# Ternary feed-forward: order of the inverse roots, of the weight copies and of the turns on TensorE

**Profiler page.** One profiled execution on the slowest core, in us unless ns is written; L12 is line 12 of the kernel. 1 busy time (PEld: TensorE's weight loads), 2 busy tenths in 40 slices (PEclk: granted clock), 3 DMA queues, 4 the chain that ended last, 5 costly groups with the idle time before them and its releaser, 6 DMA issues. The chain is left out here.

```text
span 1148.1 us, 27932 instructions
## 1 busy us (share of the span) xinstructions
PE 997.9 (87%) x9252; PEld 817.2 (71%) x9262; DVE 877.1 (76%) x2497; ACT 727.8 (63%) x2783; POOL 281.5 (25%) x517
## 2 busy tenths in 40 slices
PE   3899977577999976778999978999998997889997
PEld 3788855246777754556777758999998886667775
DVE  4799988886888865985777765656665798789996
ACT  2788777578888866985777754112211445579995
POOL 2354450011222225332322210000000131433331
PEclk8999999778999996998999998999999999899999
DMA  7440000000000000005221000000000000000000
GB/s 232 112 138 14 19 1 1 1 12 14 15 14 14 10 2 1 0 0 128 85 79 55 14 2 1 0 0 0 0 1 19 20 29 10 1 16 14 14 14 20
DMA packets 45565, 32.16 MB, mean 28 GB/s; under 512 B 17448, under 2 KB 44720, under 8 KB 45488
## 3 DMA queue, kind: packets, MB, share of 16 engines
q1 hardware_dynamic: 45488, 31.20, 9.3%
HBM read 22.80 MB, written 2.10 MB: 22 GB/s over the span
## 5 line engine op out<-in xcount | busy, mean ns | idle before, releaser
L836 ACT ACTIVATE L1a_pr<-L1a_scores,L1a_nm 128x128 f32<-128x128 f32 x256 | 93.0, 417 | 4.4 <-DVE L1a_nm L913 3.7
L836 ACT ACTIVATE L2a_pr<-L2a_scores,L2a_nm 128x128 f32<-128x128 f32 x256 | 90.9, 392 | 5.8 <-DVE L2a_nm L913 5.8
L836 ACT ACTIVATE L0a_pr<-L0a_scores,L0a_nm 128x128 f32<-128x128 f32 x256 | 90.9, 394 | 1.9 <-DVE L0a_nm L913 1.9
L836 ACT ACTIVATION_READ_ACCUMULATOR L1a_pr<-L1a_scores,L1a_nm 128x1 f32 x256 | 65.2, 255 | 0.0
L913 DVE TENSOR_REDUCE L2a_nm<-L2a_scores 128x4 f32<-128x512 f32 x64 | 42.3, 684 | 24.8 <-PE L2a_scores L682 24.8
L2075 PE MATMUL L2f_inner<-L2f_taT,L2f_loraBT 128*128 128x128 f32 x512 | 59.7, 275 | 0.9 <-DVE L2f_hs L2227 0.9
L2147 ACT COPY L2f_xTb<-L2f_xT 128x256 f32<-128x256 f32 x16 | 6.3, 409 | 84.5 <-PE L2f_inner L2064 84.5
L2064 PEld LDWEIGHTS L2f_inner<-L2f_xTb,L2f_wiT 128*128 128x128 f32 x512 | 58.3, 192 | 1.5 <-ACT L2f_loraBT L2031 1.2
L2064 PE MATMUL L2f_inner<-L2f_xTb,L2f_wiT 128*128 128x128 f32 x512 | 58.6, 275 | 0.9 <-ACT L2f_loraBT L2031 0.9
L836 ACT ACTIVATION_READ_ACCUMULATOR L0a_pr<-L0a_scores,L0a_nm 128x1 f32 x256 | 59.3, 232 | 0.0
L2075 PEld LDWEIGHTS L2f_inner<-L2f_taT,L2f_loraBT 128*128 128x128 f32 x512 | 58.4, 192 | 1.1 <-issue 1.1
(11 more groups left out here) (623 smaller groups left out, 3145.6 us busy)
## 6 DMA issues: line engine op xcount, KB each, us to landing
setup_ctx_nat<-in_ctx SPq DMA_DIRECT2D x4, 512.0 KB, 5.6
x_all<-in_x SPq DMA_DIRECT2D x1, 2048.0 KB, 12.5
L0a_ctxT<-ctxT_all SPq DMA_DIRECT2D x16, 128.0 KB, 2.0
L_ffn_w_w<-in_L_ffn_w SPq DMA_DIRECT2D x2, 1024.0 KB, 6.8
L1a_ctxT<-ctxT_all SPq DMA_DIRECT2D x16, 128.0 KB, 2.0
L2a_ctxT<-ctxT_all SPq DMA_DIRECT2D x16, 128.0 KB, 2.0
L3a_mem<-in_ctx SPq DMA_DIRECT2D x16, 128.0 KB, 2.0
out<-x_all SPq DMA_DIRECT2D x16, 128.0 KB, 1.7
```

The source lines that it names most:

```text
L836: ex = act.activation(pr[q.s][:, j, h, :], S[j][:, h * P:h * P + P], ACT.Exp, bias=nm[q.s][:, j, h:h + 1], scale=-1.0, accum_out=ls[q.s][: ...
```

**Starting point.**

| | us |
|---|---|
| median of 3 runs (1153.43 to 1157.97) | 1155.95 |
| the profiled execution's own time | 1149.81 |
| its span in the profile | 1148.1 |
| PE busy | 997.9 |
| DVE busy | 877.1 |
| ACT busy | 727.8 |
| POOL busy | 281.5 |

**Reference program.**

```python
def _L1_ffn_ref(x, w1, b1, w2, b2):
    def rmsnorm(x):
        return x * jax.lax.rsqrt(jnp.mean(x * x, axis=-1, keepdims=True) + 1e-5)
    def act_quant(x):
        scale = 127.0 / jnp.clip(jnp.max(jnp.abs(x), axis=-1, keepdims=True), 1e-5)
        return jnp.clip(jnp.round(x * scale), -128.0, 127.0) / scale   # straight-through terms left out
    def weight_quant(w):
        scale = 1.0 / jnp.clip(jnp.mean(jnp.abs(w)), 1e-5)
        return jnp.clip(jnp.round(w * scale), -1.0, 1.0) / scale
    def bitlinear(x, w, b):
        return jnp.einsum('bsd,fd->bsf', act_quant(rmsnorm(x)), weight_quant(w)) + b
    h = jax.nn.gelu(bitlinear(x, w1, b1), approximate=False)
    return bitlinear(h, w2, b2)

x = x + _L1_ffn_ref(_layernorm(x, axis=-1), L1_ffn_w1, L1_ffn_b1, L1_ffn_w2, L1_ffn_b2)
```

**Modification.** The attention ahead of the feed-forward ends with a load of the GELU table in place of the square root's, and the feed-forward has no table load of its own at its start. GpSimd splits pair 1's factors right after pair 1's roots; the roots of the other 14 sequences come behind that split, around the first addition of `b2`. VectorE takes the other sequences' statistics later too. The ten lots go through six banks in place of eight; ScalarE copies six of them ahead of pair 1 and two of `w2`'s behind pair 1's scaling, VectorE copies the last two. On TensorE the next pair's rows are turned between the two down halves, and the last pair's hidden rows are turned into the banks `H` in place of `T2`, so the wait for the previous pair's result moves to the down products.

```diff
--- before.py
+++ after.py
@@ -901,8 +901,8 @@
                         if isinstance(st, FixedStep) and NB - 3 <= st.b <= NB:
                             beside[1].add_up(act, g, st.b - NB + 3)
                 sweep(act, step, ahead=first_step)
-                if kind not in (MIXED, PLAIN):
-                    load_table(act, g, ACT.Sqrt)
+                if kind in (PRUNED, MASKED):
+                    load_table(act, g, ACT.Gelu if pruned else ACT.Sqrt)
 
             @block.vector
             def _(dve):
@@ -1648,7 +1648,7 @@
         s_h_ps, s_sq, s_gelu, s_y, s_bo, s_x = (sec.per_stream(n) for n in (
             "h_ps", "squares", "gelu", "y", "b2_added", "x_done"))
         s_ms = sec.sem("mean_square")
-        flat = T2[0] + T2[1] + H[0] + H[1]
+        turned_in = T2[0] + T2[1] + [H[0][1], H[1][1]] + T2[0] + T2[1]
         w2q = q3.rounded[:, NB // 2:NB, :].rearrange("p (c k) n -> p c (k n)", c=DC)
 
         lots = [([q3.rounded[:, f + m, c * P:c * P + P] for m in range(4)],
@@ -1658,20 +1658,31 @@
                  for s in range(NS)]
         lots += [([w2q[:, c, (f + m) * P:(f + m + 1) * P] for m in range(4)], w2T[:, f:f + 4, c * P:c * P + P])
                  for c in range(DC) for f in range(0, FC, 4)]
-        s_t_ps, s_t_sb = sec.sem("turned_ps"), sec.sem("turned_sb")
+        s_t_ps, s_t_sb, s_t_dve = sec.sem("turned_ps"), sec.sem("turned_sb"), sec.sem("turned_by_vector")
         SPLIT = 5
+        W1, B1 = range(4), range(4, 6)
+        W2_ACT, W2_DVE = range(6, 8), range(8, 10)
+
+        def turned_lot(k):
+            sources, dst = lots[k]
+            return dst, turned_in[k][:, :].bitcast(BF16)[:, 0:len(sources) * P].rearrange("p (m n) -> p m n",
+                                                                                      m=len(sources))
+
+        def turned(q):
+            return H if isinstance(q.v, int) and q.v == TURNS else T2
         with sec.block() as block:
             @block.gpsimd
             def _(pool):
                 pool.memset(a6[:, :], 0.0).then_inc(s_split, 1)
-                for n, (lo, hi) in enumerate(((0, NS), (NS, NB))):
+
+                def norm_roots(n, lo, hi):
                     pool.wait_ge(ln.s_aggr, n + 1)
                     root_ln.pool(pool, g, ln.rstd[:, lo:hi, 0], base[:, lo:hi], ln.mv[:, lo:hi, 1], 1.0, LN_EPS, n + 1)
+
+                def scale_roots(n, lo, hi):
                     pool.wait_ge(s_ms, 2 * n + 2)
-                    if n == 0:
-                        pool.wait_ge(root_ln.s, 1)
+                    pool.wait_ge(root_ln.s, n + 1)
                     root_x.pool(pool, g, root[:, lo:hi], base[:, lo:hi], ms[:, lo:hi], 1.0, 1e-5, n + 1)
-                pool.wait_ge(s_w2, 1)
 
                 def add_b2(q):
                     for s in range(NS):
@@ -1713,26 +1724,34 @@
                         pool.wait_ge(s_x[s], q.v)
                     pool.tensor_tensor(deq1[:, :], am_kept[:, :], root1[:, :], ALU.mult).then_inc(s_dq, 1)
 
+                norm_roots(0, 0, NS)
+                scale_roots(0, 0, NS)
+                pool.wait_ge(s_w2, 1)
                 for n in range(TURNS + 2):
                     if n >= 2:
                         dequant(Pair(NS * (n - 2), n - 1))
                     if n < TURNS:
                         split(Pair(NS * n, n + 1))
+                        if n == 0:
+                            norm_roots(1, NS, NB)
                         add_b2(Pair(NS * n, n + 1))
+                        if n == 0:
+                            scale_roots(1, NS, NB)
 
             @block.scalar
             def _(act):
-                act.activation(warm[:, :], g.eps[:, :], ACT.Gelu)
-                for k in range(len(lots)):
-                    act.wait_ge(s_t_ps, k + 1)
-                    sources, dst = lots[k]
-                    act.copy(dst, flat[k % 8][:, :].bitcast(BF16)[:, 0:len(sources) * P]
-                             .rearrange("p (m n) -> p m n", m=len(sources))).then_inc(s_t_sb, 1)
+
+                def take_weights(some):
+                    for k in some:
+                        act.wait_ge(s_t_ps, k + 1)
+                        act.copy(*turned_lot(k)).then_inc(s_t_sb, 1)
+                take_weights(W1)
+                take_weights(B1)
 
                 def turn_back(q, s, m):
                     act.wait_ge(s_qT_ps[1][s], q.v)
                     return act.activation(hqT[s][:, 4 * m:4 * m + 4, :],
-                                          T2[s][m][:, :].rearrange("p (c t) -> p c t", c=4),
+                                          turned(q)[s][m][:, :].rearrange("p (c t) -> p c t", c=4),
                                           ACT.Identity, bias=g.nmagic[:, 0:1])
 
                 def square(q, old, s):
@@ -1761,6 +1780,8 @@
                             act.wait_ge(s_fac[0], nxt.v)
                             act.activation(xs[s][:, :], ln.xn[s][:, :], ACT.Identity, bias=g.magic[:, 0:1],
                                            scale=fac[:, 0, s:s + 1]).then_inc(s_scaled[0][s], 1)
+                    if nxt and not cur:
+                        take_weights(W2_ACT)
                     if cur:
                         square(cur, old, 0)
                     if nxt:
@@ -1839,7 +1860,7 @@
                                               apply_absolute_value=True).then_inc(s_am[1][s], 1)
                     if old:
                         dve.wait_ge(s_qT_ps[1][1], old.v)
-                        dve.tensor_scalar(hqT[1][:, 4:8, :], T2[1][1][:, :].rearrange("p (c t) -> p c t", c=4),
+                        dve.tensor_scalar(hqT[1][:, 4:8, :], turned(old)[1][1][:, :].rearrange("p (c t) -> p c t", c=4),
                                           MAGIC, None, ALU.subtract).then_inc(s_qT2, 1)
                     if nxt:
                         dve.wait_ge(s_aT_ps, nxt.v)
@@ -1868,20 +1889,25 @@
                             apart(dve, g)
                             dve.bn_stats(g.stats[:, old.b(s), :], g.x[:, old.b(s), :])
                     if far:
+                        if nxt and not cur:
+                            mean_squares(1, NS, NB)
                         prepare(far, nxt)
                         if not nxt:
-                            mean_squares(1, NS, NB)
                             dve.wait_ge(root_x.s, 1)
                         if nxt and not cur:
                             dve.wait_ge(root_x.s, 2)
                         dequant(far, nxt)
+                        if not nxt:
+                            statistics(1, NS, NB)
+                            for k in W2_DVE:
+                                dve.wait_ge(s_t_ps, k + 1)
+                                dve.tensor_copy(*turned_lot(k)).then_inc(s_t_dve, 1)
 
                 statistics(0, 0, NS)
                 dve.tensor_copy(dw[:, :], wmean[:, 1:2].to_broadcast([P, NS])).then_inc(s_w2, 1)
                 for s in range(NS):
                     dve.memset(g.pad[0:1, s:s + 1], 0.0).then_inc(s_x[s], 1)
                 mean_squares(0, 0, NS)
-                statistics(1, NS, NB)
                 sweep_four(dve, step)
 
             @block.tensor
@@ -1889,44 +1915,59 @@
                 for k, (sources, _) in enumerate(lots):
                     if k == DC * 2:
                         bias.wait(pe)
-                    if k >= 8:
-                        pe.wait_ge(s_t_sb, k - 7)
+                    if k >= 6:
+                        pe.wait_ge(s_t_sb, k - 5)
                     for m, src in enumerate(sources):
-                        mm = pe.transpose(flat[k % 8][:, :].bitcast(BF16)[:, m * P:m * P + P], src, g.identb[:, :])
+                        mm = pe.transpose(turned_in[k][:, :].bitcast(BF16)[:, m * P:m * P + P], src, g.identb[:, :])
                     mm.then_inc(s_t_ps, 1)
-                pe.wait_ge(s_t_sb, len(lots))
+
+                def turn_next(nxt, cur):
+                    for s in range(NS):
+                        pe.wait_ge(s_scaled[0][s], nxt.v)
+                        if cur:
+                            pe.wait_ge(s_gelu[s], cur.v)
+                        for c in range(DC):
+                            mm = pe.transpose(XT[s][:, c * P:c * P + P], xs[s][:, c * P:c * P + P], g.ident[:, :])
+                        mm.then_inc(s_qT_ps[0][s], 1)
 
                 def step(old, cur, nxt):
                     if old:
+                        if isinstance(old.v, int) and old.v == 1:
+                            pe.wait_ge(s_t_sb, W2_ACT[-1] + 1)
+                            pe.wait_ge(s_t_dve, len(W2_DVE))
                         for s in range(NS):
                             pe.wait_ge(s_scaled[1][s], old.v)
-                            pe.wait_ge(s_x[s], old.v)
+                            if turned(old) is T2:
+                                pe.wait_ge(s_x[s], old.v)
                             for f in range(FC):
-                                mm = pe.transpose(T2[s][f // 4][:, f % 4 * P:f % 4 * P + P],
```

(18 more changed lines are left out.)

**Effect.** Change in run time: -0.84%.

| | before | after |
|---|---|---|
| median, us (4 runs each) | 1156.96 (1153.43 to 1158.6) | 1145.4 (1142.74 to 1146.28) |
| span of the profiled execution, us | 1148.1 | 1144.6 |
| feed-forward stage in it, us | 88.95 | 81.25 |
| the span ahead of the stage, us | 430.43 | 436.78 |
| the span behind the stage, us | 628.7 | 626.6 |

The ratio of the times is 0.9916 with a 95% interval of 0.9895 to 0.9936: faster by 0.84%, some 9.7 us of 1156.96. The stage is taken from GpSimd's first memset to the last statistics of `x`. The two spans differ by 3.5 us only, because the profiled execution of before was the fastest of its kernel (1149.81 us) and the unchanged stages ahead took 6.35 us more in the profile after. So the stage is compared, not the span: 88.95 - 81.25 = 7.70 us, which is 0.67% of the time and lies within the interval.

The account below looks back on a forecast made before the run. The prediction took GpSimd's late split factors to bound the start, VectorE the loop, and a wait for the previous pair's addition the end: 4.2 + 0 + 1.1 = 5.3 us off 1155.95, about 1150.6 us, range 1146.5 to 1155.0.

Parts of the forecast that it names:

- The first term: Start of the stage: with the powers behind pair 1's split, TensorE's 5.20 us idle shrinks to some 1 us; 4.2 us gained.
- saw that wait and expected it to hide: Start: powers delay pair 2's factors and VectorE before pair 1's maxima, to about 443.5 us; hidden, costing 0 to 1 us.
- The clock: TensorE's clock could rise earlier because its pause shrinks; a possible 1 to 2 us, not in the sum.
- ScalarE ends the wait next: Start: ScalarE, without table load and four copies, scales pair 1 at about 436 us; TensorE still idles some 1 us.
- VectorE sets the pace and six turns gain nothing: Loop: VectorE works 8.92 us from maxima to maxima, its work unchanged; removing ScalarE's 0.40 us wait gains 0.
- The end: End of the stage: other banks remove TensorE's 1.02 us wait before turning the last hidden rows; 1.1 us with signal delay.
- The way to a slower kernel: Loop: second down half behind the turn delays VectorE 1 us in six turns, powers eat start's gain; about 1162 us.
- the forecast's base: The whole kernel's time before the change, 1155.95 us, from which the forecast subtracted its 5.3 us.

**Why the kernel got faster, and where the prediction was right and wrong.**

The main cause is the start of the layer 1 feed-forward stage. GpSimd had taken two powers for the 14 sequences that came later, 2.58 us each, ahead of the split of the first pair's factors, and TensorE stood idle for 5.20 us until that split. With the powers behind the split the first product with `w1` started 7.40 us into the stage instead of 12.25, and up to the loop the stage won 5.20 of its 7.70 us (88.95 to 81.25). With the old order of the roots put back into the changed kernel the stage took 86.08 us and the time was 0.9993 of before (0.9973 to 1.0013).

The order is needed, but it is not enough. Alone in the kernel before it won 2.47 us of the stage (86.48), and the time was 0.9987 (0.9962 to 1.0012); with the whole new start alone, and the turns and banks of before behind it, the stage took 82.90 us and the time was 0.9932 (0.9908 to 0.9956). Which other part of the start makes the difference is not shown. The nearest candidate is ScalarE's table load and four of its ten copies, which no longer stand ahead of pair 1's scaling. But with these put back the scaling came at 7.02 us, as with the order alone, and still the stage took 81.34 us, because pair 2's up products met the clock at 2.4 GHz (2.59 us against 5.07). In waits they cost pair 2 1.19 us; by the times, 0.9952 (0.9929 to 0.9975) against 0.9916 (0.9895 to 0.9936), between nothing and some 9 us.

Point by point:

- The first term, 4.2 us from the start, was right in mechanism and low by 1 us. It was reckoned on the first pair: TensorE's wait ahead of its turn falls from 5.20 to some 1 us. It was gone in one execution of the changed kernel and 0.88 us in the other, and the first product with `w1` came 4.85 us earlier (12.25 to 7.40). What was kept was set by the second pair, whose up products started 4.32 us earlier (20.27 to 15.95 us into the stage), since they now waited 4.60 us for GpSimd's root of the 14 others. The prediction saw that wait and expected it to hide; what it cost against the first pair's gain is 4.85 - 4.32 = 0.53 us, within the 0 to 1 us that it gave. VectorE's first maxima came 13.08 us into the stage (449.86 - 436.78), where the forecast had them (443.5 us, that is 13.1).
- The clock, named as a possible 1 to 2 us and left out of the sum, gave the rest. From the start of the second pair's up products TensorE took 5.08 us before, all at 1.2 GHz, and 4.15 us after, where the granted clock rose in the middle: 0.93 us. A second execution of the changed kernel took 4.70, two kernels with the same start 3.96 and 4.04, and one with the table load and all copies put back on ScalarE 2.59, wholly at 2.4 GHz. The kernel before, the one with the old order put back and the one with the new order alone took 5.07 or 5.08. So there was a gain wherever the whole new start was in, and its size changes from run to run. The Trainium skill says the same of this ramp in "TensorE: Matmul & The Clock Gate", Part 1: the throttled clock is the default, activity releases it, and when it rises differs between runs of one kernel. The rows agree on the last point, with 4.15 and 4.70 us.
- "ScalarE ends the wait next" was right: where a wait was left, ScalarE's scaling ended it. That scaling came 4.61 us into the stage, 1 us earlier than the forecast's 436 us (5.6 into it). The table load's price was a row of the profile, 1.28 us. By the Trainium skill, "ScalarE: Activation LUTs", What ACT_TABLE_LOAD costs, a switch of tables costs 1283 ns and a drain of about 1380 ns more. The load agrees, 1.28 us; the drain does not show here: the first activation began 1.29 us after the load's start (430.43 and 431.72). Nor does it at the end of this feed-forward in the kernel before, where a load began 0.02 us behind ScalarE's last activation (516.76 and 516.78) and the next activation 1.30 us later (518.08).
- "VectorE sets the pace and six turns gain nothing" was right for the loop and wrong for what follows it. With the next rows turned behind both down halves the four turns between the loop's maxima took 35.04 us, and 35.03 with the change. The step that failed is the carrying over of the loop's limit to the last steps: there is no fourth pair left to prepare, VectorE has less to do and waited 1.48 us for the last pair's GELU. There the wait is for TensorE's products and ScalarE's GELU behind them, the earlier turn counts, and it won 1.04 us (7.79 to 6.75 us between the last two maxima, the same in every execution of either kind).
- The loop became 0.34 us shorter in all (35.37 to 35.03), in the kernels where VectorE copies two lots of weights ahead of it, whatever the turn. The cause is open.
- The end, 1.1 us for the turned hidden rows in banks of their own, was right: 10.97 to 9.85 us from the last maxima to the end, 1.12 us.
- The way to a slower kernel did not happen: the second down half, now behind the turn, did not hold VectorE up (35.03 us for four turns with it there, 35.04 without).

The sum of what the profile shows is 5.20 + 0.34 + 1.04 + 1.12 = 7.70 us against the 5.3 us predicted. The time fell to 1145.4 us, 9.7 us by the ratio of 0.9916, below the range of 1146.5 to 1155.0; faster by over 0.5% had been given 0.42 and within 0.5% 0.52, so the likeliest case was the wrong one. From the forecast's base of 1155.95 us the ratio's interval gives 1143.8 to 1148.6 us, which reaches into the range. The mechanism was right in the main; the terms that were short are the start's clock (0.93 us, left out), the last step (1.04 us, put at nothing) and the loop (0.34 us). The stage explains 7.1 to 7.7 us (two profiles), and the interval of the ratio reaches from 7.4 to 12.2 us. Whether the 2 us between them are noise or an effect outside the stage is not settled. Unchanged stages behind it took 626.6 us in one profile of the changed kernel, 633.1 in the other and 628.7 before. But the mean granted clock of a whole execution was 0.957 to 0.961 in 11 of the changed kernel's 14 and 0.944 to 0.955 in all 44 of the kernel before run beside these kernels, and within the stage it rose only from 0.89 to 0.92 and 0.94 in the two profiles, which is at most 0.004 of the whole (0.05 x 82 / 1150), where the whole differs by some 0.009 (0.959 against 0.950). That points outside the stage, and no run isolates it.

**What to carry to other kernels.**

In the filling of a pipeline, look for the work of later items that stands ahead of the first item's chain, and free the other engines' way to the first item with it: here the new order alone won 2.47 us up to the loop, the whole new start 4.6 to 5.7 in four executions. After such a move ask what the second item waits for, as it may keep less than the first gains. A loop's limit holds only while each step has all its parts; the steps behind the loop, where a part falls away, need their own reading.

**What the runs showed of the hardware.**

- VectorE's multiplication of two SBUF operands of 14 columns took 0.17 us before and 0.68 and 0.65 us after, where GpSimd added `b2` at the same time. Timeline of the changed kernel:

```profile
444.96 1.40 POOL L1691 TENSOR_TENSOR x_all<-x_all,L_ffn_b 128x256 f32<-128x256 f32 x2
445.03 0.68 DVE L1808 TENSOR_TENSOR L1f_ms<-L1f_ln_mv,L1f_ln_rstd 128x14 f32<-128x14 f32 x1 [1.73 <-POOL L1f_ln_rstd L1607]
...
445.74 0.65 DVE L1811 TENSOR_TENSOR L1f_ms<-L1f_ms,L1f_ln_rstd 128x14 f32<-128x14 f32 x1
```

  Each ends about when one of GpSimd's two additions does. That is 0.99 us on the way to GpSimd's second root, which the second pair waited for. The same two rows read 0.69 and 0.65 us in the second execution of the changed kernel, and 0.17 and 0.17 with the old order put back, where no addition ran beside them. With the copies back on ScalarE the first began during the second addition and took 0.41 us, to 0.03 us behind its end, and the other, behind it, 0.17. The Trainium skill, "SBUF — State Buffer", says that a VectorE operation with two SBUF inputs and a GpSimd operation that reads SBUF share a port pair, and that the later one is blocked for the whole instruction; the rows agree. No kernel here tried the roots without the addition between them.
- GpSimd's power costs by the column: 0.71 us for 2 columns, 2.58 for 14, so some 0.16 us for each more ((2.58 - 0.71) / 12).
- Unchanged stages differ from run to run by up to 8 us ahead of this one (430.4 to 438.6) and 7 us behind it; within a stage, counts from its own first instruction repeat to some hundredths of a us wherever TensorE's clock is not in play.
